# Opening inside the first attention, routing dealt out over the shared expert, routed experts without a loop on TensorE

### What does this kernel compute?

```python
x = x + tanh(g_xattn[0]) * attention0(layernorm(x), ctx, Wq, bq, Wk, bk, Wv, bv, Wp, bp, itok)  # 16 heads of 16, rotary positions
x = x + tanh(g_ffn[0])   * moe(layernorm(x), gate_w, gate_bias, w1, w2, w3, sw1, sw2, sw3)
x = x + tanh(g_xattn[1]) * attention1(layernorm(x), ctx, mask, ...)                             # 16 heads of 64
x = x + tanh(g_ffn[1])   * quantised_mlp(layernorm(x), ...)

def moe(xt):                                    # E = 8 experts, TOPK = 2, inner width 512
    scores = softmax(xt @ gate_w.T)
    _, indices = top_k(scores + gate_bias, 2)
    weights = take_along_axis(scores, indices)
    y = sum over chosen e of weights[e] * mlp(xt, w1[e], w2[e], w3[e])
    return y + mlp(xt, sw1, sw2, sw3)           # the shared expert
def mlp(x, w1, w2, w3): return (silu(x @ w1.T) * (x @ w3.T)) @ w2.T
```

### What does the change do?

Three parts. The set-up, the first statistics and the weight split become functions that the first attention's block calls on each engine ahead of its own work; X is asked for in four parts behind the first context. In the shared expert the routing is cut finer and some of it put between `h` and `hl`, the patterns are made by one-input operations with a scalar per lane on f16 numbers, and the second layer comes one step later, with a fifth slot in the rings of `hh` and `hl`. In the routed experts TensorE's 72 steps are written out, with one load of the expert's number each, a step ahead; the other engines keep their loops.

```diff
-def setup_phase(nc, ctx, X, x_d, itok_d, g_x_d, g_f_d, consts):
-def load_split(nc, ctx, tag, jobs, width, beside=None):
+def opening(nc, ctx, X, st, mean, rstd, sources, w_d, W, consts):
+    def small_loads(sp):          # positions, gates, then the four weights
...
+        for i, n in enumerate("qkvp"):
+            sp.dma_start(stage[i][:]..., w_d[n]...).then_inc(w_in[i], 16)
+    def x_loads(sp):
+        for i in range(PARTS):    # PARTS = 4
+            sp.dma_start(X[:, i * PART:(i + 1) * PART, :], xv[:, i * PART:(i + 1) * PART, :]).then_inc(x_in[i], 16)
+    def prepared(dve):            # the angles as before, with the weights' low halves inside
...
+        for i, n in enumerate("qkvp"):
+            dve.wait_ge(w_hi, i + 1)
+            nc.vector.tensor_tensor(W[n][1][:], stage[i][:], W[n][0][:], ALU.subtract).then_inc(w_lo, 1)
...
+    def measures(dve):
+        for i in range(PARTS):
+            dve.wait_ge(x_in[i], 16)
+            for t in range(i * PART, (i + 1) * PART):
+                last = tile_stats(nc, X, st, t)
+            last.then_inc(measured, 1)
...                               # mean and rstd as before
+    def activations(act):
+        act.wait_ge(g_in, 32)
+        nc.scalar.activation(gates[:], graw[:], ACT.Tanh)
+        for i, n in enumerate("qkvp"):
+            act.wait_ge(w_in[i], 16)
+            nc.scalar.activation(W[n][0][:], stage[i][:], ACT.Copy).then_inc(w_hi, 1)
+        act.wait_ge(reduced, 1)
...                               # two Sin
+        act.wait_ge(root_in, 1)
+        nc.scalar.activation(t0[:], v[:], ACT.Sqrt).then_inc(root_out, 1)
 def attention0(...):
         def _(sp):
+            small_loads(sp)
             for i, n in enumerate("qkvp"):
                 sp.dma_start(bias[:, i, :], ...)
-            for b in range(3):
-                context(b)
+            context(0)
+            x_loads(sp)
+            context(1)
+            context(2)
         def _(act):
+            activations(act)
             act.wait_ge(cleared, CLEARED)
-            act.wait_ge(nb_ready, 1)
         def _(dve):
+            first, last = prepared
+            first(dve)
...                               # the biases
+            last(dve)
             nc.vector.scalar_tensor_tensor(nb[:], mean[:], -1.0, rstd[:], ALU.mult, ALU.mult)
 def moe_shared(...):
+    RING = FK + 1                 # hh, hl: slot g % RING in place of g % FK
-    COUNT_AT, IDS_AT = 4, 13
+    COUNT_AT, IDS_AT, LAG = 6, 12, 2
+    TURN = FK + 1
-                if g % FK == 0 and g:
-                    for t in range(g - 4, g):
+                if g % FK == 1 and g >= TURN:
+                    for t in range(g - TURN, g - 1):
                         down(t)
-            def patterns(n):
-                link(V.tensor_tensor(equal, sid..., pairs(outer, n)..., ALU.is_equal))
-                V.tensor_tensor(where[n % 2], lane..., pairs(inner, n)..., ALU.is_equal)
-                link(V.tensor_tensor(which[n % 2], equal, pairs(tok, n)..., ALU.mult))
+            def patterns(n, half):
+                for q in range(2 * half, 2 * half + 2):
+                    V.tensor_scalar(where[n % 2][:, q, :], lane[:], inner[:, k, t:t + 1], None, ALU.is_equal)
+                    last = V.tensor_scalar(which[n % 2][:, q, :], sid[:], outer[:, k, t:t + 1], tok[:, t:t + 1], ALU.is_equal, ALU.mult)
             for g in range(STEPS):
                 hidden(g)
+                between(g)
...
                 low(g)
                 routing(g)
 def mlp_phase(...):
+            chosen = {}
             def expert(st):
+                if st not in chosen:
+                    chosen[st] = bass.ds(pe.value_load(ETAB[0:1, st:st + 1], ...), 1)
+                return chosen[st]
...
+                if not last_one:
+                    expert(st + 1)
                 if not first:
                     down(st - 1)
...
-            steps_of(pe, n, step)
+            for st in range(n):
+                step(st, st % 4, lambda d: (st + d) // 4, st == 0, st == n - 1)
```

More of the change, by code:

```diff
@@ L109, in setup_phase @@
     pos = s.sb("pos", [P, TILES, 2])
[L110 to L115, removed]
-    graw = s.sb("graw", [P, 4])
-    x_in, pos_in, g_in = s.sem("x_in"), s.sem("pos_in"), s.sem("g_in")
+    ang, turns, red, mag, sn, cs = (s.sb(n, [P, TILES, 2, 4]) for n in ("ang", "turns", "red", "mag", "sn", "cs"))
+    graw = s.sb("graw", [P, 4])
+    stage = [s.sb(f"stage{i}", [P, KD * D]) for i in range(4)]
+    dm, v, t0, r = (s.sb(n, [P, TILES]) for n in ("dm", "v", "t", "r"))
+    PARTS = 4
+    PART = TILES // PARTS
+    x_in, pos_in, g_in = [s.sem(f"x_in{i}") for i in range(PARTS)], s.sem("pos_in"), s.sem("g_in")
+    w_in, w_hi, w_lo = [s.sem(f"w_in{i}") for i in range(4)], s.sem("w_hi"), s.sem("w_lo")
     pool_steps, masks_ready, reduced = s.sem("pool_steps"), s.sem("masks_ready"), s.sem("reduced")
-    sin_ready, dve_steps = s.sem("sin_ready"), s.sem("dve_steps")
+    sin_ready, dve_steps, measured, root_in, root_out = (s.sem(n) for n in ("sin_ready", "dve_steps", "measured", "root_in", "root_out"))
+    sums = s.sem("sums")
     inv = (1.0 / (np.float32(100.0) ** (np.arange(0, 8, 2, dtype=np.float32) / np.float32(8)))).astype(np.float32)
@@ L123, in setup_phase @@
     two_pi_lo = 2 * math.pi - two_pi_hi - two_pi_mid
[L124 to L145, removed]
-            pool.wait_ge(pool_steps, n)
[L148 to L197, removed]
@@ new lines, in small_loads @@
+    def small_loads(sp):
+        sp.dma_start(pos_i[:], itok_d.rearrange("(t p) c -> p t c", p=P)).then_inc(pos_in, 16)
+        sp.dma_start(graw[:, 0:2], g_x_d.partition_broadcast(P)).then_inc(g_in, 16)
+        sp.dma_start(graw[:, 2:4], g_f_d.partition_broadcast(P)).then_inc(g_in, 16)
+        for i, n in enumerate("qkvp"):
+            sp.dma_start(stage[i][:].rearrange("p (k n) -> p k n", k=KD), w_d[n].rearrange("(k p) n -> p k n", p=P)).then_inc(w_in[i], 16)
+    def x_loads(sp):
+        xv = x_d.rearrange("(t p) d -> p t d", p=P)
+        for i in range(PARTS):
+            sp.dma_start(X[:, i * PART:(i + 1) * PART, :], xv[:, i * PART:(i + 1) * PART, :]).then_inc(x_in[i], 16)
@@ new lines, in masks @@
+    def masks(pool):
+        n = 0
+        for m in (ident, ident16, identb):
+            nc.gpsimd.memset(m[:], 0.0).then_inc(pool_steps, 1)
+            n += 1
+            pool.wait_ge(pool_steps, n)
+            nc.gpsimd.affine_select(out=m[:], in_=m[:], compare_op=ALU.not_equal, fill=1.0, base=0,
+                                    pattern=[[-1, P]], channel_multiplier=1).then_inc(pool_steps, 1)
+            n += 1
+        nc.gpsimd.memset(is0[:], 0.0).then_inc(pool_steps, 1)
+        nc.gpsimd.memset(not0[:], 1.0).then_inc(pool_steps, 1)
+        n += 2
+        pool.wait_ge(pool_steps, n)
+        nc.gpsimd.affine_select(out=is0[:], in_=is0[:], compare_op=ALU.not_equal, fill=1.0, base=0,
+                                pattern=[[0, 1]], channel_multiplier=1).then_inc(masks_ready, 1)
+        nc.gpsimd.affine_select(out=not0[:], in_=not0[:], compare_op=ALU.not_equal, fill=0.0, base=0,
+                                pattern=[[0, 1]], channel_multiplier=1).then_inc(masks_ready, 1)
@@ new lines, in prepared, with link @@
+    def prepared(dve):
+        ch = Chain(dve_steps, 0)
+        ch.begin(0)
+        def link(ins):
+            ch.link(dve, ins)
+        dve.wait_ge(pos_in, 16)
+        link(nc.vector.tensor_copy(pos[:], pos_i[:]))
+        for j in range(4):
+            link(nc.vector.tensor_scalar(ang[:, :, :, j], pos[:], float(inv[j]), None, ALU.mult))
+        link(nc.vector.tensor_scalar(turns[:], ang[:], 1.0 / (2 * math.pi), ROUND, ALU.mult, ALU.add))
+        link(nc.vector.tensor_scalar(turns[:], turns[:], ROUND, None, ALU.subtract))
+        f = "p t c j -> p (t c j)"
+        r2, t2, a2 = red[:].rearrange(f), turns[:].rearrange(f), ang[:].rearrange(f)
+        link(nc.vector.scalar_tensor_tensor(r2, t2, -two_pi_hi, a2, ALU.mult, ALU.add))
+        link(nc.vector.scalar_tensor_tensor(r2, t2, -two_pi_mid, r2, ALU.mult, ALU.add))
+        link(nc.vector.scalar_tensor_tensor(r2, t2, -two_pi_lo, r2, ALU.mult, ALU.add))
+        link(nc.vector.tensor_scalar(red[:], red[:], 3.1415925, -3.1415925, ALU.min, ALU.max))
+        link(nc.vector.tensor_scalar(mag[:], red[:], -1.0, None, ALU.mult))
+        link(nc.vector.tensor_tensor(mag[:], mag[:], red[:], ALU.max))
+        nc.vector.tensor_scalar(mag[:], mag[:], -1.0, math.pi / 2, ALU.mult, ALU.add).then_inc(reduced, 1)
+        for i, n in enumerate("qkvp"):
+            dve.wait_ge(w_hi, i + 1)
+            nc.vector.tensor_tensor(W[n][1][:], stage[i][:], W[n][0][:], ALU.subtract).then_inc(w_lo, 1)
+        dve.wait_ge(sin_ready, 2)
+        dve.wait_ge(masks_ready, 2)
+        se = sn[:].rearrange("p (b e) c j -> p b e (c j)", e=2)[:, :, 0, :]
+        ce = cs[:].rearrange("p (b e) c j -> p b e (c j)", e=2)[:, :, 0, :]
+        link(nc.vector.tensor_scalar(se, se, not0[:, 0:1], None, ALU.mult))
```

(177 more changed lines are left out.)

15 lines of the change are left out of this document (9 added, 6 removed).

### Where does the old version spend its time?

The page is one execution under the profiler, slowest core; times in us unless marked ns, Lnnn a source line. Parts: engine busy times, 40 slices in busy tenths (PEclk is TensorE's granted clock), DMA queues, the critical chain, the costliest instruction groups (busy, mean ns, idle before and its releaser), DMA issues. The chain is left out here.

```text
span 2097.3 us, 45658 instructions
## 1 busy us (share of the span) xinstructions
PE 1748.2 (83%) x14369; PEld 1164.1 (56%) x14375; DVE 1394.8 (67%) x2959; ACT 1113.3 (53%) x2609; POOL 979.6 (47%) x1528
## 2 busy tenths in 40 slices
PE   0588888887477879999996899999999999997467
PEld 0344445444334446666664677777777777775223
DVE  4356666766566634444444787888888888877796
ACT  1256666665543212222221666666666666676766
POOL 1655555550644112232223566666666666653004
PEclk9689999999589989999997999999999999999697
DMA  3000000000523011222223322222333233321002
GB/s 106 10 12 12 10 10 10 10 5 1 159 78 100 16 41 56 62 78 68 68 59 83 93 72 72 73 71 73 82 76 86 71 78 75 81 62 34 9 1 80
DMA packets 89635, 117.64 MB, mean 56 GB/s; under 512 B 16808, under 2 KB 59056, under 8 KB 89520
## 3 DMA queue, kind: packets, MB, share of 16 engines
q1 hardware_dynamic: 81072, 94.28, 16.7%
q0 software_dynamic: 6528, 17.83, 3.1%
q10 hardware_dynamic: 1920, 4.19, 0.6%
HBM read 56.36 MB, written 17.83 MB: 35 GB/s over the span
## 5 line engine op out<-in xcount | busy, mean ns | idle before, releaser
L1068 POOL TENSOR_SCALAR a_P<-a_P,a_RS 128x256 f32<-128x256 f32 x512 | 253.0, 494 | 229.7 <-DVE a_RS L1361 198.9
L1242 ACT ACTIVATE a_P<-a_pS,a_NM 128x256 f32<-128x256 f32 x512 | 238.0, 471 | 175.4 <-DVE a_NM L1357 174.0
L815 DVE TENSOR_REDUCE a_M<-a_pS 128x2 f32<-128x512 f32 x256 | 164.6, 685 | 144.0 <-PE a_pS L626 143.5
L1251 ACT ACTIVATE a_PH<-a_pT 128x512 f16<-128x512 f32 x256 | 153.5, 600 | 68.5 <-PE a_pT L1164 61.8
L1357 DVE TENSOR_REDUCE a_NM<-a_pS 128x2 f32<-128x512 f32 x256 | 174.6, 682 | 19.9 <-PE a_pS L1156 14.4
L1367 DVE TENSOR_TENSOR a_PL<-a_pT,a_PH 128x512 f16<-128x512 f32 x256 | 172.5, 674 | 12.0 <-ACT a_PH L1251 11.9
L754 ACT ACTIVATE a_PT<-a_pT 128x512 f32<-128x512 f32 x256 | 138.9, 597 | 71.3 <-PE a_pT L645 71.0
L1164 PE MATMUL a_pT<-g_ident,a_P 128*128 128x128 f32 x1024 | 155.3, 274 | 18.6 <-POOL a_P L1068 18.5
L1164 PEld LDWEIGHTS a_pT<-g_ident,a_P 128*128 128x128 f32 x1024 | 118.8, 141 | 39.2 <-POOL a_P L1068 24.6
L2017 ACT ACTIVATE me_hh<-me_pH 128x512 f16<-128x512 f32 x72 | 43.0, 597 | 175.2 <-PE me_pH L2004 155.7
L1155 PE MATMUL a_pS<-a_KD,a_QS 128*128 128x256 f16 x512 | 125.7, 273 | 0.0
(11 more groups left out here) (452 smaller groups left out, 5187.0 us busy)
## 6 DMA issues: line engine op xcount, KB each, us to landing
a_KD<-a_KN SPq DMA_DIRECT2D x128, 128.0 KB
a_QS<-a_QN SPq DMA_DIRECT2D x128, 128.0 KB
ms_stage<-mw SPq DMA_DIRECT2D x36, 256.0 KB, 2.7
ys<-me_yb SPq DMA_DIRECT2D x72, 128.0 KB
a_ctxin<-ctxT SPq DMA_DIRECT2D x32, 256.0 KB, 2.8
a_KZ<-a_KN SPq DMA_DIRECT2D x64, 128.0 KB
g_X<-x SPq DMA_DIRECT2D x1, 4096.0 KB
rows<-mr_row SPq DMA_DIRECT2D x32, 128.0 KB, 2.0
```

Source lines behind the costliest of these rows:

```text
L815: nc.vector.reduce_max(M[:, :, a, p2], pS[a][:], AX.X).then_inc(s_max.sem, 1)
L1068: last = nc.gpsimd.tensor_scalar(P32[u % 4][:, a, :], P32[u % 4][:, a, :], RS[u % 4][:, a:a + 1], LIFT, ALU.mult, ALU.mult)
L1242: last = nc.scalar.activation(P32[u % 4][:, a, :], pS[u % 2][:, a, :], ACT.Exp, bias=NM[u % 4][:, a:a + 1], accum_out=SM[u % 4][:, a:a + 1])
L1251: nc.scalar.activation(PH[p2 % 2][:, :, :, j * P:(j + 1) * P].rearrange("p a k q -> p (a k) q"), pT[u % 2][:].rearrange("p a k q -> p (a k ...
```

### What were the times without the change?

| | us |
|---|---|
| median of three runs | 2100.45 |
| profiled execution, its own time | 2099.02 |
| its span | 2097.3 |
| TensorE busy | 1748.2 |
| VectorE busy | 1394.8 |
| ScalarE busy | 1113.3 |
| GpSimd busy | 979.6 |
| first matmul starts at | 52.90 |
| shared expert's first and last `h` | 588.2, 754.6 |
| routed experts' first and last gate matmul | 772.9, 1110.0 |

### What was predicted before the run?

The prediction took the opening, shared expert and routed experts as following one another, each on the path to the end. Gains of 17, 28 and 7 us sum to 52 us, so 2048 us, range 2034 to 2066.

### What happened to the run time?

The edit saved 1.6% of the run time.

The changed kernel takes 2062.56 us (median of four runs, 2058.04 to 2071.16) against 2097.39 us (median of four, 2092.13 to 2104.28) for the kernel before: ratio 0.9843, 95% interval 0.9809 to 0.9876. The profiled execution took 2062.86 us, its span is 2060.9 us, 36.4 us shorter than before.

A forecast was written before the change was run, and what follows sets the result against it.

The forecast's parts named there:

- Opening: Start of first attention: ScalarE's first context copy, set by the statistics, moves from 50.81 to 33 to 34 us; gain about 17 us.
- Routed experts: Routed experts' stage: TensorE's gaps at the 17 turns of its loop, 6.6 us, go when written out; gain 7 us.
- The danger that was named: Routed experts: TensorE waits for instructions, clock falls from 0.99 to 0.84, about 60 us; some 2108 us; slower chance 0.03.
- Shared expert: Shared expert stage: of some 37 us of TensorE's waits, 8 to 10 stay; gain 28 us.
- The first: Shared expert, VectorE: a pattern group of about 2.5 us becomes eight small operations, 1.3 us, fitting beside a step.
- The second claim: Shared expert, TensorE: with the second layer a step later, most of the 12.6 us wait for low halves goes.
- The granted clock: Where stalls held the clock at 0.84 to 0.92, it may add a few us to the gain.

### Why was the prediction right on the total and wrong on the shared expert?

The forecast was 2048 us, 52 us less, with a range of 2034 to 2066; the kernel took 2062.56 us, 35 us less (ratio 0.9843), near the upper end. The cause of the gain is three stages that follow one another, each on the path: the opening gave 14.5 us, the shared expert with the way to the next stage 13.4 us, the routed experts 10.3 us, by the first and last starts of the same tiles in the two traces. Their sum was forecast as 52 us and measured as 38.2. That the time still fell into the range is owed to the range's width and, for 3.3 us, to luck: a gain in the routed experts that no step of the forecast had; the largest term, the shared expert, came out at under half.

- **Opening, forecast 17 us, 14.5 measured.** It was forecast that ScalarE's first context copy, ahead of which nothing of the attention runs, stays behind the statistics of the layernorm and starts at about 33 to 34 us instead of 50.81 (the terms named for it, 12, 7, 10.55 and 3 us, make 32.6). It starts at 36.26. The order was right; what was left out is that the first instructions start 2.7 us later (the first load is issued at 3.51 us, before at 0.83), and that VectorE's first cast, 0.19 us before, now meets GpSimd's clearing of the attention's tiles and takes 3.74 us. In all seven traces with this opening the cast starts at 7.53 to 7.63 us and ends at 11.26 to 11.28, right behind the last large memset (11.22 or 11.23); no run moved the memsets away. The Trainium skill, page "SBUF — State Buffer", section "Who interferes with whom", says that GpSimd shares a pair of ports with VectorE, that casts can take it in some of their modes, and that whoever issues first holds it for the whole instruction while the other waits. The trace agrees in kind, by the ends just given. It differs in one thing: the cast waited through several memsets and not through one.
- **Routed experts, forecast 7 us, 10.3 measured.** It was forecast that TensorE's waits at the 17 turns of its loop, 6.6 us, go when its steps are written out. They went, and no wait for instructions took their place: 0.8 us of waiting is left from the first to the last gate matmul. The other 3.7 us were not foreseen: TensorE was busy for 329.7 us before and for 326.0 us after with the same 2261 matmuls, and why is not shown. The danger that was named, a TensorE that waits for instructions at a lower clock, did not come about: the granted clock is 0.99 as before.
- **Shared expert, forecast 28 us, 13.4 measured (11.2 from the first to the last product `h`, which is called the stage here, 2.2 on the way from there to the routed experts).** This is the step that failed. TensorE's waits of some 37 us in this stage were to fall to 8 to 10 us; 28.3 us were left. Two claims stood behind it.

  The first was that a group of patterns falls from 2.5 to 1.3 us of VectorE. Counted on the timeline from one start to the next, without waits, the patterns' operations took 29.1 us before and 31.0 us after in 16 groups, 1.8 and 1.9 us each; before, the results of the three passes were also waited for, 5.5 us in all, which makes 2.2 us a group. So the new patterns are hardly cheaper over the stage, 1.5 us where GpSimd is idle and more beside it. They still paid, since they wait for nothing between themselves and half of them stands in the time in which VectorE waits for the high half: TensorE's 17.5 us of waiting for patterns are gone, and with the three wide operations put back, each group whole behind the low half, the stage took 172.5 us in place of 155.2.

  The second claim, that the second layer a step later frees TensorE of most of its wait for the low half, was true of that wait (12.6 to 2.5 us) and false of the stage. Four results go through two banks, and VectorE comes to them only behind the product and the routing of one more step, so TensorE waits 24.3 us for results instead, falls to its lower clock level, and then keeps VectorE waiting. The granted clock, which was to add a few us to the gain, went from 0.93 to 0.91 over the stage.

  With the second layer alone put back to its old step the stage took 146.3 us, and the kernel 0.9764 of before; with room for all four results in the two banks, and VectorE taking them by pairs, it took 135.3 us, and the kernel 2039 us. With the way to the next stage, that is 6.9 and 17.7 us less than in the changed kernel: so much the later second layer and the two banks cost. Both act on the same wait, and the two are not to be added. With the room for four results the shared expert is 31.1 us shorter than before, so the forecast 28 us could be had; the step that was left out is the wait for VectorE to empty the two banks.
- **What was not it.** ScalarE waits 28.8 us in this stage for expert weights, which looked like the pace of its first half. With 34 of the 36 weight loads left out the stage took 154.0 us, and with the way to the next stage 171.7 us in place of 171.3: the wait only changed its name.
- **Outside the three places.** The second attention, not touched, is 3.8 us longer than before. In the trace this lies in the five stretches, a turn long each, that hold a jump back of VectorE's loop, 97.7 to 98.8 us each against 97.4 or 97.5 before, while the stretches ahead of them and behind them differ by 0.1 us. Why stays open; VectorE does not stop there (0.53 to 0.75 us behind the jumps, 0.52 to 0.56 before). That the place of VectorE's code can cost far more was shown. With the old shared stage in the changed kernel the second attention took 784.4 us, because VectorE stopped for 4 us once in each turn of its loop, and the kernel came out at 0.9988 of before, with the gains of the opening and of the routed experts given back. With 80 tiny memsets on VectorE ahead of the routed experts and nothing else changed it took 763.6 us, the kernel 0.9878. That last ratio is what the opening and the routed experts bring without the shared stage, some 26 us; by the trace they are 24.8 of the 38.2 us that the three stages gave. From 0.9878 to the 0.9843 of the whole change is some 7 us for the shared expert, less than the 13.4 us of the traces, but the two intervals (0.9835 to 0.9921, 0.9809 to 0.9876) overlap.

### What carries over to other kernels?

A wait that a reordering removes has to be followed to the next one on the same chain: here TensorE's wait for the low half of the hidden layer, 12.6 us, became a wait of 24.3 us for results to be taken out, because two banks stood between four products and a VectorE that works in order and had one more step to do first. Before work is moved behind a further step, count the buffers on its output side as well as those on its input side. And where a variant is longer than its own stage explains, compare the untouched stages: a loop elsewhere may have been moved to a bad place by a different number of instructions ahead of it, as in the second attention here, 784.4 us against 763.6.

### What did the runs show of the hardware?

A loop's speed hung on how much code stood ahead of it: with the old shared stage in the changed kernel VectorE stopped 4 us in each of five turns of the second attention's loop, right behind the jump back, the instruction queue q14 moved 91 packets, and the second attention took 784.4 us; with 80 more instructions ahead of the same loop there was no stop, q14 moved 66 packets, and it took 763.6 us. The Trainium skill, page "Runtime: NRT & Kernel Launch", section "Instruction fetch mechanics", says that a taken branch to code outside the pages at hand has to wait for a transfer of that code. The traces agree: the extra packets and the stops come and go together, and the stops stand at the taken jumps alone. For which engine the packets were, the traces don't tell.

Short VectorE operations met GpSimd in the shared stage of the changed kernel as well: a 128x128 f16 pattern took 0.24 us where GpSimd was idle (at 654.36 us) and 0.68 us beside GpSimd's split of weights (at 653.15 us).
